# An audio tower in one program: loads counted by several semaphores, and the identity built inside stage one

### What is the reference?

```python
h = ewma_both_ways(x).T @ W.T + b                   # token layer
h = h + attention(layernorm(h), Wq, Wk, Wv)         # one head, rotated q and k
h = h + dense_and_sparse_ffn(layernorm(h), ...)     # 16 heads, causal, then FFN, and 2 of 8 experts
h = h + local_attention(layernorm(h), Wqkv, Wout)   # 16 heads, window of 128
h = h + quantised_ffn(layernorm(h), w1, b1, w2, b2)
```

### What does the change do?

It has four parts. The identity's block goes; its instructions stand in stage one's block, and TensorE waits for `ready`. The loads of stage one count on three semaphores: `load_x` (batch 0 of `x`), `load_w` (the four weights) and `load` (the other seven, the rest of `x` last), each awaited at its first reader. Stage one's counters get semaphores of their own, named `a_...`, which are cleared after it. In stage d the masks are loaded first, and the rows of ones and `wo` after the second head group on a semaphore `d_late`, awaited at the first `second` unit.

```diff
-def stage_tok_attn(nc, keep, sems, io, h, ident, identb, scratch, cleared):
+def stage_tok_attn(nc, keep, sems, io, h, ident, identb, ready, scratch, cleared):
...
-        c = m.counts(xs=1, scan=2, ew=1, h=3, stats=6, mv=6, ve=1, rstd=1, u=6, uT_hi=4, uT_lo=4, rope_mul=16,
+        own = SharedSemaphores(nc, sems)
+        c = dict(xs=1, scan=2, ew=1, h=3, stats=6, mv=6, ve=1, rstd=1, u=6, uT_hi=4, uT_lo=4, rope_mul=16,
...
+        c = {k: Count(own, f"a_{k}", n) for k, n in c.items()}
...
-        loads = 16 * 11
+        W_LOADS, REST_LOADS = 16 * 4, 16 * 7
+        load_x = Memory(nc, sems, keep).stage_sem("a_load_x")
+        load_w = Memory(nc, sems, keep).stage_sem("a_load_w")
 
         @block.sync
         def _(sp):
-            sp.dma_start(wt_raw[:], io["L0_tok_W"].rearrange("(c p) d -> p c d", p=P)).then_inc(load, 16)
-            sp.dma_start(x_sb[:], io["x"].rearrange("b c t -> c b t")).then_inc(load, 16)
+            rows = io["x"].rearrange("b c t -> c b t")
+            sp.dma_start(wt_raw[:], io["L0_tok_W"].rearrange("(c p) d -> p c d", p=P)).then_inc(load_w, 16)
+            sp.dma_start(x_sb[:, 0:1], rows[:, 0:1]).then_inc(load_x, 16)
...
+            sp.dma_start(half[:], io["minus_half"]).then_inc(load, 16)
             sp.dma_start(cos[:], io["cos_one"]).then_inc(load, 16)
             sp.dma_start(sin[:], io["sin_one"]).then_inc(load, 16)
             sp.dma_start(mask[:], io["mask_next"]).then_inc(load, 16)
-            sp.dma_start(half[:], io["minus_half"]).then_inc(load, 16)
+            sp.dma_start(x_sb[:, 1:B], rows[:, 1:B]).then_inc(load, 16)
             sp.wait_ge(zeroed, 1)
-            sp.wait_ge(load, loads)
+            sp.wait_ge(load, REST_LOADS)
...
-            pe.wait_ge(load, loads)
+            pe.wait_ge(ready, 4)
+            pe.wait_ge(load_w, W_LOADS)
...
+                    if i == 0 and isinstance(t, int) and t == 0:
+                        pe.wait_ge(load, REST_LOADS)
...
-            keep.shared.start(pool, c)
             pool.memset(decay[:], 0.9).then_inc(set_const, 1)
+            for k, t in enumerate((ident, identb)):
+                pool.memset(t[:], 0.0).then_inc(ready, 1)
+                pool.wait_ge(ready, 2 * k + 1)
+                pool.affine_select(out=t[:], in_=t[:], compare_op=ALU.not_equal, fill=1.0, base=0,
+                                   pattern=[[-1, P]], channel_multiplier=1).then_inc(ready, 1)
+            own.start(pool, c)
             pool.memset(zeros[:], 0.0).then_inc(zeroed, 1)
-            pool.wait_ge(load, loads)
+            pool.wait_ge(load_w, W_LOADS)
...
+                    if isinstance(t, int) and t == -1:
+                        pool.wait_ge(load, REST_LOADS)
...
             dve.wait_ge(set_const, 1)
+            dve.wait_ge(load_x, 16)
...
+                if kind == "tok" and args[0] == 0 and isinstance(t, int) and t == -1:
+                    dve.wait_ge(load, REST_LOADS)
...
-        keep.shared.close(c)
-        return [zeroed, load, set_wT, set_hi, set_lo, set_scale, set_const]
+        return [zeroed, load, load_x, load_w, set_wT, set_hi, set_lo, set_scale, set_const] + list(own.held.values())
...
-    n_loads = n_front + 16 * (4 if local else 10)
+    n_loads = n_front + 16 * (2 if local else 10)
+    late = m.sem("d_late") if local else None
...
+    def load_late(sp):
+        sp.dma_start(k_st[STACK:ROWS], io["one_rows"]).then_inc(late, 16)
+        sp.dma_start(wo[:], io["L1_attn_Wout"].rearrange("(k p) e -> p k e", p=P)).then_inc(late, 16)
...
                     pe.wait_ge(set_const, 2)
+                    if local:
+                        pe.wait_ge(late, 32)
...
                 if local:
+                    load_rest(sp)
                     sp.wait_ge(c["parts_out"].sem, at("parts_out", -1, 1))
                     for g in range(GROUPS):
                         step.load_group(-1, g)
-                        if g == 0:
-                            load_rest(sp)
+                        if g == 1:
+                            load_late(sp)
```

More of the change, by code:

```diff
@@ L278, in stage_tok_attn @@
         block = stack.enter_context(nc.Block(no_gpsimd_drain=True))
-        loads = 16 * 11
+        W_LOADS, REST_LOADS = 16 * 4, 16 * 7
+        load_x = Memory(nc, sems, keep).stage_sem("a_load_x")
+        load_w = Memory(nc, sems, keep).stage_sem("a_load_w")
         @block.sync
         def _(sp):
-            sp.dma_start(wt_raw[:], io["L0_tok_W"].rearrange("(c p) d -> p c d", p=P)).then_inc(load, 16)
-            sp.dma_start(x_sb[:], io["x"].rearrange("b c t -> c b t")).then_inc(load, 16)
+            rows = io["x"].rearrange("b c t -> c b t")
+            sp.dma_start(wt_raw[:], io["L0_tok_W"].rearrange("(c p) d -> p c d", p=P)).then_inc(load_w, 16)
+            sp.dma_start(x_sb[:, 0:1], rows[:, 0:1]).then_inc(load_x, 16)
             for n, name in enumerate(("L0_attn_Wq", "L0_attn_Wk")):
-                sp.dma_start(w_raw[:, n], io[name].rearrange("(p c) d -> p c d", c=KC)).then_inc(load, 16)
-            sp.dma_start(w_raw[:, 2], io["L0_attn_Wv"].rearrange("(c p) d -> p c d", p=P)).then_inc(load, 16)
+                sp.dma_start(w_raw[:, n], io[name].rearrange("(p c) d -> p c d", c=KC)).then_inc(load_w, 16)
+            sp.dma_start(w_raw[:, 2], io["L0_attn_Wv"].rearrange("(c p) d -> p c d", p=P)).then_inc(load_w, 16)
             for k in range(2):
@@ L857, in load_rest @@
         sp.dma_start(mask_k[:], io["mask_window_k" if local else "mask_causal_k"]).then_inc(load, 16)
-        sp.dma_start(k_st[STACK:ROWS], io["one_rows"]).then_inc(load, 16)
-        sp.dma_start(wo[:], src.rearrange("(k p) e -> p k e", p=P)).then_inc(load, 16)
         if not local:
+            sp.dma_start(k_st[STACK:ROWS], io["one_rows"]).then_inc(load, 16)
+            sp.dma_start(wo[:], src.rearrange("(k p) e -> p k e", p=P)).then_inc(load, 16)
             sp.dma_start(r_raw[:], io["L0_ffn_router_w"].rearrange("(k p) e -> p k e", p=P)).then_inc(load, 16)
@@ L2474, in audio_tower @@
         ready = keep.sem("const_ready")
-        with nc.Block(no_gpsimd_drain=True) as block:
-            @block.gpsimd
-            def _(pool):
-                for k, t in enumerate((ident, identb)):
-                    pool.memset(t[:], 0.0).then_inc(ready, 1)
-                    pool.wait_ge(ready, 2 * k + 1)
-                    pool.affine_select(out=t[:], in_=t[:], compare_op=ALU.not_equal, fill=1.0, base=0,
-                                       pattern=[[-1, P]], channel_multiplier=1).then_inc(ready, 1)
-                pool.wait_ge(ready, 4)
         chosen = keep.sb("chosen", [TT, NTILES, 2], F32)
@@ L2493, in audio_tower @@
         with ExitStack() as sems:
-            used = stage_tok_attn(nc, keep, sems, io, h, ident, identb, scratch, cleared)
+            used = stage_tok_attn(nc, keep, sems, io, h, ident, identb, ready, scratch, cleared)
             with ExitStack() as room:
```

### What does the profiler show before the change?

How to read it: one execution, slowest core, us unless ns; L and a number is a source line. 1 busy time by engine, 2 the same in 40 slices (tenths; PEclk the granted TensorE clock), 3 DMA queues, 4 the chain that set the end, 5 groups by cost and what they waited for, 6 DMA issues and landing times. The chain is left out here.

```text
span 1881.3 us, 32093 instructions
## 1 busy us (share of the span) xinstructions
PE 1468.7 (78%) x10886; PEld 1156.3 (61%) x10886; DVE 1132.2 (60%) x2505; ACT 700.0 (37%) x1428; POOL 287.8 (15%) x224
## 2 busy tenths in 40 slices
PE   1578784688968978879398999788577978899565
PEld 1467683456646646654287888677465767677435
DVE  2665653676676675764455443467566675767476
ACT  0122231144434444445254554343222423234275
POOL 1111001304003102310000000752202220200000
PEclk9688896698978988979699999889888989899878
DMA  2000002607116215310271333420447352330001
GB/s 95 1 1 1 0 1 82 178 2 199 34 34 178 56 34 145 98 38 11 82 238 40 103 103 92 108 67 12 124 99 189 85 148 53 100 99 4 3 1 66
DMA packets 102307, 141.24 MB, mean 75 GB/s; under 512 B 30291, under 2 KB 91068, under 8 KB 102140
## 3 DMA queue, kind: packets, MB, share of 16 engines
q1 hardware_dynamic: 86018, 120.93, 22.6%
q0 software_dynamic: 12672, 13.45, 2.6%
q10 hardware_dynamic: 3456, 4.77, 0.9%
HBM read 77.17 MB, written 61.27 MB: 74 GB/s over the span
## 5 line engine op out<-in xcount | busy, mean ns | idle before, releaser
L1210 ACT ACTIVATE b_probs<-b_ps 125x500 f32<-125x500 f32 (+1 forms) x352 | 187.3, 568 | 156.6 <-PE b_ps L1073 139.2
L1460 DVE TENSOR_REDUCE b_neg<-b_ps 125x1 f32<-125x500 f32 (+3 forms) x304 | 183.8, 645 | 80.1 <-PE b_ps L1039 70.8
L1033 PE MATMUL b_ps<-b_k_st,b_q_st 96*125 96x500 bf16 (+3 forms) x512 | 151.2, 340 | 51.3 <-DMA b_k_st<-scratch_stacks 24.7
L1210 ACT ACTIVATE d_probs<-d_ps 125x504 f32<-125x504 f32 (+1 forms) x176 | 100.2, 588 | 170.4 <-PE d_ps L1073 153.7
L1069 PE MATMUL b_ps<-b_q_st,b_k_st 99*125 99x500 bf16 (+3 forms) x512 | 148.3, 342 | 13.8 <-ACT b_probs L1210 11.1
L1460 DVE TENSOR_REDUCE d_neg<-d_ps 125x2 f32<-125x504 f32 (+2 forms) x176 | 114.5, 677 | 54.0 <-PE d_ps L1036 47.5
L1033 PEld LDWEIGHTS b_ps<-b_k_st,b_q_st 96*125 96x125 bf16 x512 | 74.3, 150 | 91.8 <-DVE b_neg L1460 28.9
L1033 PE MATMUL d_ps<-d_k_st,d_q_st 96*125 96x252 bf16 (+2 forms) x384 | 98.9, 291 | 25.1 <-DMA d_wo<-in_L_attn_Wout_dram 20.1
L180 PE MATMUL c_ps<-c_hd,c_dw_hi 128*128 128x500 f32 x192 | 80.6, 420 | 46.2 <-DVE c_ag L2117 25.4
L1069 PE MATMUL d_ps<-d_q_st,d_k_st 99*125 99x252 bf16 (+2 forms) x384 | 93.5, 280 | 27.4 <-ACT d_probs L1210 14.5
L1069 PEld LDWEIGHTS b_ps<-b_q_st,b_k_st 99*125 99x125 bf16 x512 | 69.7, 148 | 58.2 <-ACT b_probs L1210 40.1
(11 more groups left out here) (381 smaller groups left out, 4001.8 us busy)
## 6 DMA issues: line engine op xcount, KB each, us to landing
scratch_stacks<-b_part SPq DMA_DIRECT2D x48, 375.0 KB, 4.8
scratch_stacks<-d_part SPq DMA_DIRECT2D x48, 375.0 KB, 4.7
b_q_st<-scratch_stacks SPq DMA_DIRECT2D x16, 562.5 KB, 5.1
b_k_st<-scratch_stacks SPq DMA_DIRECT2D x16, 562.5 KB, 6.8
d_q_st<-scratch_stacks SPq DMA_DIRECT2D x16, 562.5 KB, 5.1
d_k_st<-scratch_stacks SPq DMA_DIRECT2D x16, 562.5 KB, 6.7
c_xrows<-scratch_slots SPq DMA_DIRECT2D x54, 128.0 KB, 2.1
c_ew_raw<-in_L_ffn_ew_dram SPq DMA_DIRECT2D x24, 256.0 KB, 6.8
```

What stands on the lines that cost most here:

```text
L1033: mm = pe.matmul(out, q_st[0:STACK, hh, i * TT:(i + 1) * TT], k_st[0:STACK, hh, k0:k0 + n], start=True, stop=True)
L1210: act.activation(dst, second_out(x, unit), ACT.Exp).then_inc(c["exp"].sem, 1)
L1460: dve.tensor_reduce(dst, ps[:TT, bank, 0:per * n].rearrange("p (m n) -> p m n", n=n), AX_X, ALU.max, negate=True).then_inc(free_sem(t, p), 1)
```

### How long did it take before?

| what | us |
|---|---|
| three runs | 1876.32, 1880.91, 1885.32 |
| median | 1880.91 |
| profiled execution | 1883.1 |
| span in its profile, first to last instruction | 1881.3 |

### Did it help?

Change in run time: -0.74%.

Measured on one chip with the kernel before beside it: 1868.31 us after (median of 5, 1864.95 to 1872.05) against 1880.91 us (median of 5). The ratio is 0.9926, 95% interval 0.9908 to 0.9944, so 13.9 us (10.5 to 17.3) are gone, where 16.4 were forecast; the two medians alone differ by 12.6.

The account below looks back on a forecast made before the run. It took TensorE to bound the stages' middles, but chains of single engines to bound the openings the change touches. -14.0 + 1.2 - 3.6 = -16.4 us against the 1880.91 median gave 1864.5, range 1859 to 1872.

Parts of the forecast that it names:

- the give-back in stage two: Stage two's attention: maxima's DMA beside large loads takes 7.9 us from issue to matmul, returning 1.3 of 4.9 us gained.
- Start of the program: Program start: without the identity's barrier, GpSimd scales Wq at 12.0 instead of 26.03, 14.0 us off.
- should still be about 7: Program start, sign to check: the gap in front of GpSimd's first AFFINE_SELECT stays about 7 us.
- Rival (a): Program start: weight loads don't land early, queues serving the lot together; -10.9 us in all, 1870.0; chance 0.10.
- Rival (b): Program start: GpSimd's scaling pays the code gap again, 6.98 us later; -9.4 us in all, 1871.5; chance 0.06.
- Opening of the first multi-head stage: Barrier to first power: 64 counter increments instead of 49 cost 1.2 us; 30 more clearings, 2.3 us, stay hidden.
- Register rows: TensorE's loops in two stages: 110 fewer register rows, taken as 0 us gained, 8.6 us at most.
- rival (d): TensorE's loops: the register rows were on the path, down to -25.0 us in all, 1855.9; chance 0.05.
- Opening of stage two's attention: TensorE's first matmul waits only for masks and first pair, 4.9 us sooner; net gain 3.6 us.
- rival (c): Stage two's gain vanishes, a wait for maxima or late loads replacing it; -12.8 us in all, 1868.1; chance 0.12.
- Rival (e): Whole kernel: a later stage takes back what the start gives, no change at the end, 1881; chance 0.02.
- Rival (f): Multi-head stages where TensorE pauses: longer at the half clock level, slower overall, 1891; chance 0.02.

Follow-up runs that it names:

- decay_last: Changed kernel with the memset of `decay` moved behind the two identities; 1863.97 us in a single execution.
- loads_wait: Changed kernel with SyncE waiting for both identities before it issues the first load; 1865.85 us in a single execution.
- best: Changed kernel with identities by DMA, first scaling on VectorE, weight split behind first scan, dummy GpSimd operation, multi-head counters started in initial block; 1851.26 us, ratio 0.9868.
- only_own: Kernel before with nothing but stage one's counters on semaphores of their own; 1876.11 us, ratio 1.0005.
- only_start: Kernel before with only the change to stage one's loads and the identity, counters still shared and stage two's loads as before; 1864.07 us, ratio 0.9933.
- ident_in: Kernel before with the identity built inside stage one, all eleven loads on one semaphore in their old order; 1867.53 us, ratio 0.9952.
- own_d: Kernel before with stage one's counters on their own semaphores and stage two's loads moved as in the change; 1876.16 us, ratio 0.9994.
- after_again: The changed kernel itself measured and traced once more, nothing altered; 1864.98 us, ratio 0.9916.
- late_first: Changed kernel with stage two's late loads issued behind the first head group instead of the second; 1861.49 us in a single execution.
- masks_second: Changed kernel with stage two's two masks issued right behind the first group's q and k instead of ahead; 1863.70 us in a single execution.

### Why the prediction came out as it did

The forecast was 1864.5 and its range 1859 to 1872; 1868.31 lies inside, 3.8 above. The mechanism came out as described except for one term, the give-back in stage two. Two terms were mis-sized in the forecast's favour, and what is missing is 2.9 us at the start and 0.9 at stage two. By its steps:

**Start of the program** was right in mechanism and mis-sized: 14.0 forecast, 11.2 at the scaling. The chain was the one described (`decay`, identities, counters, `zeros`, scaling), the weights were in before GpSimd, and the rest landed by 17.91 where 18.0 was said, under the cover. What failed is the term "the identity work took 0.74 to 8.80, 8.06 us with its code gap". The gap was copied from a row at which no transfer was in flight, into a place where the change itself puts the loads beside it. `decay_last` and `loads_wait` show that these are the cause. The gap was 10.02 for 6.98, 3.0 us more; the counters, 1.9 for 2.19, gave a little back, so that scaling came 2.8 us late. The sign named for this, a gap that "should still be about 7", did not hold.

Rival (a) is out: the weights landed at 7.1, where 8.2 was forecast, and GpSimd releases TensorE. Rival (b) is out: from the end of `zeros` to the scaling there are 0.1 us. The Trainium skill (GPSIMD Engine Reference, 2.1 Instruction dispatch) gives about 6 us for the first call to a freshly loaded kernel. Here such a gap shows once, at the program's first AFFINE_SELECT (or TENSOR_SCALAR, where that comes first), and it is longer than that figure: 7.0 us alone and 9.1 to 10.4 beside loads; the measurement decides.

**Opening of the first multi-head stage**: +1.2 forecast, 5.00 - 3.82 = 1.18 measured, 5.00 from barrier to power in the second trace too. `best` started the counters elsewhere and got them back. The 30 more clearings stayed hidden: GpSimd's gap in the block before, ahead of `b_ones`, grew from 0.23 to 2.16 us, while VectorE's wait for the loads there was 11.47 us, 11.48 before.

**Register rows**: nothing was taken, and nothing shows. `only_own` took them away and added the 1.2 us of counters: 1.0005 (0.9986 to 1.0024) is +0.9 us (-2.6 to +4.5), so the rows gave between 3.8 us and nothing, and not rival (d)'s 8.6. The traces agree, within the clock's spread: from the power to stage two's opening the kernels that keep the rows have 1051.6 (before), 1045.1 (`only_start`) and 1041.5 us (`ident_in`), those without 1044.5 (`only_own`), 1039.6 (`own_d`), 1046.9 (after) and 1044.5 (`after_again`). An effect of 2 or 3 us can't be told from that.

**Opening of stage two's attention**: -3.6 forecast, -2.7 measured, from two errors that partly cancel. The gross gain was 4.9 in the prediction and 2.7 in fact, because the step added only the 0.75 us in which SyncE issues the masks, and nothing for what the masks ahead do to the landing of the pair: 8.7 to 9.0 us after issue in seven executions (`late_first` apart), against 7.6 in `masks_second`. And 6.6 was the luckiest of the landings without masks ahead: the others are 6.9, 7.4, 7.6, 7.8 and 8.0. The give-back of 1.3 didn't happen: the maxima's transfer was issued at 1369.40 and read at 1375.79, 6.4 us as before, though the last pair had landed only at 1352.75 + 20.6 = 1373.4. It was 6.4 in every other execution too, but for the 7.3 of `late_first` with its lower clock. The loaded row of 7.9 was the wrong neighbour. No wait for the maxima or for the two late loads showed at the first L1094; rival (c) is out, although its 1868.1 is the number nearest to the measured one.

**Sum.** Forecast -14.0 + 1.2 - 3.6 = -16.4, found -11.1 + 1.2 - 2.7 = -12.6. The medians gave 12.6 less, and the ratio 13.9 with an interval from 10.5 to 17.3; that the first agrees with the traces to the digit is chance. Rival (e) is out, since `only_start` keeps the start's gain to the end. Rival (f), slower by the clock, did not come: 0.870 beside 0.873.

### What carries over to other kernels?

A program's first operation on GpSimd whose code has to be fetched can put its gap, 7 to 10 us here, on the critical path when others wait for it; taking such work off that engine gave this kernel 8.3 us at the first `h`. When a change puts transfers beside a stretch, take that stretch's duration from a row that also has transfers beside it, or widen the range by what is known of such neighbours. When a wait is narrowed to the transfers that its reader needs, count all of these together, from the first issue to the last landing: changing their order moved the pair by 2 us and the reader by 0.7 at most.

### What did the runs show of the hardware?

The gap ahead of GpSimd's first fetched operation is 6.98 to 7.35 us with no load in flight (four kernels) and 9.11 to 10.40 with loads (seven kernels); with a tensor_scalar as the first such operation it is 8.11 and 8.79. The plain memsets ahead of it pay nothing: they start at 0.74 and 1.40.

The window tables print a granted clock of 1.00 for the program's first microseconds, but the first twelve matmuls on the first tokens took 645 ns each there before, 642 in `after_again` and 529 after, where the quickest of the same line take 377:

```profile
L327 PE MATMUL a_ps<-a_tok_wT,a_ew 128*125 128x256 f32 x12 | 5.5, 645 | 6.4 <-issue 6.4
```

In after, 529 is a mean of two levels: of the twelve, the first ones take 631 and the last four 379, though the table has 1.00 from 25 to 30 us throughout. So a 1.00 at the start of a program should be checked against the duration of a matmul; why the table has it there stays open.
